# First attention: keys kept whole in HBM and loaded in whole rows; own-tile masks of query tiles 1 to 3 applied by GpSimd after the exponential

### What is the reference?

```python
k = (x @ Wk.T + bk).reshape(B, T, nh, hs).transpose(0, 2, 1, 3)      # B 4, T 512, 16 heads of 16
...
masked = jnp.where(causal[None], key_scores[:, None, :], -jnp.inf)
_, top_k_idx = jax.lax.top_k(masked, k_val)                          # k_val 64
...
logits = jnp.einsum('bhtd,bhtkd->bhtk', q, sparse_k) * scale
probs = jax.nn.softmax(logits, axis=-1)
out = jnp.einsum('bhtk,bhtkd->bhtd', probs, sparse_v)
```

### What was edited?

- Own and far keys go to one HBM tensor in the layout of the key tile. A step's keys are loaded by three DMAs with whole rows (4 heads of 768 columns), not by six in pieces of 128 and 64 columns. The stores write pieces of 128 and 64 columns. A step's key load waits for the far keys too.
- Projected columns are permuted on the host so that a partition is a (dimension, head) pair.
- The far loads of steps 0 and 1 move from ScalarE's queue to SyncE's.
- For tiles 1 to 3 the own-column mask matmul goes. ScalarE makes a 0/1 integer mask per batch, and GpSimd multiplies the bits of the exponentials with it, as integers, in place. TensorE's value matmuls wait for that product.
- In the lead-in ScalarE's fill of the selector rows goes ahead of the high parts, and VectorE's reciprocal of the later batches' deviations goes behind the second tile of step 0.

```diff
-                    part = scratch[x.b, 1, 3 - n:3, :, heads, :]
-                    sp.dma_start(own_cols(ks[x.g][at, :]),
-                                 part.rearrange("m d h (t n) -> (m d) (h t) n", n=P)).then_inc(ld[x.g], 16)
-            def load_far(x):
-
-                if x.g == 0 or x.n == 2:
-                    sp.wait_ge(s["wf"], 96 * (x.b + 1))
+            def load_keys(x):
+
+                if x.g % 2 == 0:
+                    sp.wait_ge(wr[x.g + 1], 48 * (x.b + 1))
+                sp.wait_ge(s["wf"], 96 * (x.b + 1))
                 for slot, n in runs:
-                    part = far_scratch[x.b, 3 - n:3, :, x.g * GH:(x.g + 1) * GH, :]
-                    sp.dma_start(copy_rows(ks[x.g][D * slot:D * (slot + n), :], KW)[:, :, P:KW],
-                                 part.rearrange("m d h (t n) -> (m d) (h t) n", n=SEL)).then_inc(lf[x.g], 16)
+                    part = kept_k[x.b, x.g // 2, 3 - n:3, :, x.g % 2 * GH:(x.g % 2 + 1) * GH, :]
+                    sp.dma_start(ks[x.g][D * slot:D * (slot + n), :], part.rearrange("m d h n -> (m d) (h n)")
+                                 ).then_inc(ld[x.g], 16)
...
+                    if m // 2:
+                        to = kept_k[b, m % 2, 2 - n].rearrange("d h (t n) -> (d h) t n", n=KW)[:, :, 0:P]
+                        sp.dma_start(to, copy_rows(buf[u % 4], P)).then_inc(wr[u % 4], 16)
+                    else:
+                        sp.dma_start(kept_q[b, m, n].rearrange("d h n -> (d h) n"), buf[u % 4]).then_inc(wr[u % 4], 16)
...
                     for m in range(2):
-                        sp.dma_start(far_scratch[b, 2 - n, :, m * P // D:(m + 1) * P // D, :].rearrange("d h n -> h d n"),
-                                     s[buf][:, m * TPB * SEL:(m + 1) * TPB * SEL]).then_inc(s["wf"], 16)
+                        sp.dma_start(far_place(b, n, m), copy_rows(s[buf][:, m * TPB * SEL:(m + 1) * TPB * SEL], SEL)
+                                     ).then_inc(s["wf"], 16)
...
                 bank = col_slot(col["own", x.n, t])
-                nc.tensor.matmul(s.ps[:, bank, :], c.identb[:, :],
-                                 mask_own[x.bp][:, None, t * P:(t + 1) * P].to_broadcast([P, GH, P]), start=True, stop=False)
                 if t == 0:
+                    nc.tensor.matmul(s.ps[:, bank, :], c.identb[:, :],
+                                     mask_own[x.bp][:, None, :].to_broadcast([P, GH, P]), start=True, stop=False)
...
                 pe.wait_ge(s["ex"], col["far" if t else "own", x.n, t] + 1)
+                if t:
+                    pe.wait_ge(s["msk"], 3 * x.n + t)
...
+                nc.scalar.copy(mask_own[b % 2], s.ps[:, bank, 0:P]).then_inc(s["kp"], 1)
+                nc.scalar.activation(keep[b % 2], s.ps[:, bank, P:T], ACT.Relu, bias=c.ones[:, 0:1]).then_inc(s["ex"], 1)
...
+            act.wait_ge(s["sel"], 1)
+            key_selector(0)
             for m in range(4):
                 qk_high(0, m)
-            act.wait_ge(s["sel"], 1)
-            key_selector(0)
...
-            load_far(Step(0))
-            load_far(Step(1))
...
+            def hide_unchosen(x, t):
+
+                pool.wait_ge(s["ex"], col["own", x.n, t] + 1)
+                block = copy_rows(own[(4 * x.n + t) % RING], P).bitcast(I32)
+                nc.gpsimd.tensor_tensor(block, block, keep[x.bp][:, None, (t - 1) * P:t * P].to_broadcast([P, GH, P]),
+                                        ALU.mult).then_inc(s["msk"], 1)
```

More of the change, by code:

```diff
@@ L28 @@
 I16 = mybir.dt.int16
+I32 = mybir.dt.int32
 U16 = mybir.dt.uint16
@@ L1891, in sparse_attention @@
     row, col = sparse_slots(B, LEAD, SHIFT_AT)
-    scratch = nc.dram_tensor(f"{name}_scratch", [B, 2, 3, D, H, T], BF16, kind="Internal").ap()
-    far_scratch = nc.dram_tensor(f"{name}_far_scratch", [B, 3, D, H, TPB * SEL], BF16, kind="Internal").ap()
+    kept_q, kept_k = (nc.dram_tensor(f"{name}_{n}", [B, 2, 3, D, H // 2, cols], BF16, kind="Internal").ap()
+                      for n, cols in (("kept_q", T), ("kept_k", KH)))
     sems = ["var", "sd", "dve", "pre", "hb", "hsd", "hm", "hall", "xn", "hi", "mid", "lo",
-            "wr0", "wr1", "wr2", "wr3", "ld0", "ld1", "ld2", "ld3", "lf0", "lf1", "lf2", "lf3", "wf",
-            "zero", "sel", "pool", "ks", "st", "ex", "sc", "mx", "nmd", "rp", "vs", "ov", "of", "g", "rk", "pick", "pickb",
+            "wr0", "wr1", "wr2", "wr3", "ld0", "ld1", "ld2", "ld3", "wf",
+            "zero", "sel", "pool", "ks", "st", "ex", "sc", "mx", "nmd", "rp", "vs", "ov", "of", "g", "rk", "msk", "kp", "pick", "pickb",
             "fhi", "frest", "fmid", "flo", "fz"]
@@ L1905, in sparse_attention @@
             ("hstt", NT * 6, F32), ("top", NT, F32), ("bottom", NT, F32), ("most", 1, F32), ("warm", 1, F32),
-            ("maskb", 2 * KH, BF16), ("mo", 2 * T, BF16), ("mf", 2 * 3 * P, BF16), ("ksr", T, F32), ("kcol", TPB, F32),
+            ("maskb", 2 * KH, BF16), ("mo", 2 * P, BF16), ("keep", 2 * 3 * P, I32), ("mf", 2 * 3 * P, BF16), ("ksr", T, F32), ("kcol", TPB, F32),
             ("junk", P, F32), ("eq", P, F32), ("gb", TPB * T, BF16), ("pickf", 6 * SEL, F32), ("pickh", 6 * SEL, BF16),
@@ L1925, in sparse_attention @@
         hi, mid, lo = ([s[n][:, i * T:(i + 1) * T] for i in range(4)] for n in ("hib", "midb", "lob"))
-        ld, wr, lf = ([s[f"{n}{i}"] for i in range(4)] for n in ("ld", "wr", "lf"))
+        ld, wr = ([s[f"{n}{i}"] for i in range(4)] for n in ("ld", "wr"))
         maskb = [s["maskb"][:, i * KH:(i + 1) * KH] for i in range(2)]
-        mask_own = [s["mo"][:, i * T:(i + 1) * T] for i in range(2)]
+        mask_own = [s["mo"][:, i * P:(i + 1) * P] for i in range(2)]
+        keep = [s["keep"][:, i * 3 * P:(i + 1) * 3 * P] for i in range(2)]
         mask_far = [s["mf"][:, i * 3 * P:(i + 1) * 3 * P] for i in range(2)]
@@ L1955, in far_cols, with far_place @@
             return ap.rearrange("p (t n) -> p t n", n=KW)[:, 0:3, P:KW]
+        def far_place(b, n, m):
+            return kept_k[b, m, 2 - n].rearrange("d h (t n) -> (d h) t n", n=KW)[:, :, P:KW]
         class Step:
@@ L1966, in _, with load_queries @@
             runs = ((0, 3), (3, 2), (5, 1))
-            def load(x):
+            def load_queries(x):
                 if x.g % 2 == 0:
-                    for p in range(x.g, x.g + 2):
-                        sp.wait_ge(wr[p], 48 * (x.b + 1))
+                    sp.wait_ge(wr[x.g], 48 * (x.b + 1))
                 for slot, n in runs:
[L1974 to L1977, removed]
-                    part = scratch[x.b, 1, 3 - n:3, :, heads, :]
-                    sp.dma_start(own_cols(ks[x.g][at, :]),
-                                 part.rearrange("m d h (t n) -> (m d) (h t) n", n=P)).then_inc(ld[x.g], 16)
@@ L1982, in load_far @@
-            def load_far(x):
-                if x.g == 0 or x.n == 2:
-                    sp.wait_ge(s["wf"], 96 * (x.b + 1))
+                    part = kept_q[x.b, x.g // 2, 0:n, :, x.g % 2 * GH:(x.g % 2 + 1) * GH, :]
+                    sp.dma_start(qs[x.g][D * slot:D * (slot + n), :], part.rearrange("m d h n -> (m d) (h n)")
+                                 ).then_inc(ld[x.g], 16)
[3 more added lines that the diff above has]
+                sp.wait_ge(s["wf"], 96 * (x.b + 1))
@@ L1991, in store @@
             def store(b, p):
                 u, m = 4 * b + p, QK_ORDER[p]
-                heads = slice(m % 2 * P // D, (m % 2 + 1) * P // D)
                 for n, buf, sem in ((0, hi, s["hi"]), (1, mid, s["mid"]), (2, lo, s["lo"])):
                     sp.wait_ge(sem, u + 1)
-                    part = 2 - n if m // 2 else n
-                    sp.dma_start(scratch[b, m // 2, part, :, heads, :].rearrange("d h n -> h d n"), buf[u % 4]
-                                 ).then_inc(wr[u % 4], 16)
+                    if m // 2:
[3 more added lines that the diff above has]
+                        sp.dma_start(kept_q[b, m, n].rearrange("d h n -> (d h) n"), buf[u % 4]).then_inc(wr[u % 4], 16)
@@ L2004, in store_far @@
                     for m in range(2):
-                        sp.dma_start(far_scratch[b, 2 - n, :, m * P // D:(m + 1) * P // D, :].rearrange("d h n -> h d n"),
-                                     s[buf][:, m * TPB * SEL:(m + 1) * TPB * SEL]).then_inc(s["wf"], 16)
+                        sp.dma_start(far_place(b, n, m), copy_rows(s[buf][:, m * TPB * SEL:(m + 1) * TPB * SEL], SEL)
+                                     ).then_inc(s["wf"], 16)
             store(0, 0)
             store(0, 1)
[L2010 to L2015, removed]
+            for n in range(3):
+                if n == 2:
+                    store(0, 2)
+                    store(0, 3)
+                load_queries(Step(n))
+                load_keys(Step(n))
             for n in range(STEPS):
@@ L2024, in _ @@
                         sp.wait_ge(s["st"], last + 1)
-                    load(Step(n + 3))
                     if x_.g == 1 and x_.b + 1 < B:
                         store_far(x_.b + 1)
```

(28 more changed lines are left out.)

### Where does the old version spend its time?

How to read it: one execution, slowest core, us unless ns; L and a number is a source line. 1 busy time by engine, 2 the same in 40 slices (tenths; PEclk the granted TensorE clock), 3 DMA queues, 4 the chain that set the end, 5 groups by cost and what they waited for, 6 DMA issues and landing times. The chain is left out here.

```text
span 956.3 us, 13421 instructions; the slowest of 8 cores (951.9 to 956.3 us)
## 1 busy us (share of the span) xinstructions
PE 837.5 (88%) x4824; PEld 490.5 (51%) x4833; DVE 621.6 (65%) x1328; ACT 398.0 (42%) x672; POOL 84.2 (9%) x237
## 2 busy tenths in 40 slices
PE   8997598999999998999907899989988898898786
PEld 6885356566556565444304433344465565454465
DVE  1674466677886897647987498277532688385483
ACT  1215236444433343347884537510104421546334
POOL 1001001112011120000000002020000000013000
PEclk9899799999989999999858999999999999999999
DMA  8820873764464900000001482030000020470000
GB/s 230 278 76 23 166 100 77 108 114 79 93 95 70 160 34 17 1 0 1 1 0 35 128 209 81 1 132 0 1 0 1 1 67 0 95 214 2 1 1 12
DMA packets 90981, 64.63 MB, mean 68 GB/s; under 512 B 55707, under 2 KB 82081, under 8 KB 90530
## 3 DMA queue, kind: packets, MB, share of 16 engines
q1 hardware_dynamic: 86930, 62.98, 29.8%
q10 hardware_dynamic: 3984, 0.79, 0.4%
HBM read 50.12 MB, written 13.63 MB: 67 GB/s over the span
## 5 line engine op out<-in xcount | busy, mean ns | idle before, releaser
L1275 DVE TENSOR_REDUCE a_nmf<-a_ps 128x1 f32<-128x512 f32 (+3 forms) x108 | 65.7, 664 | 21.4 <-PE a_ps L901 13.2
L2610 DVE TENSOR_REDUCE a_nmf<-a_ps 128x2 f32<-128x384 f32 (+1 forms) x112 | 63.7, 572 | 15.7 <-PE a_ps L2244 14.3
L146 PE MATMUL a_ps<-identb 128*128 128x512 bf16 x251 | 69.7, 396 | 0.8 <-PEq L104 0.8
L1667 ACT ACTIVATE a_pt<-a_ps 128x512 f32<-128x512 f32 (+1 forms) x108 | 56.7, 590 | 26.6 <-PE a_ps L913 21.1
L2925 ACT ACTIVATE a_own<-a_ps 128x512 f32<-128x512 f32 x64 | 38.2, 597 | 43.6 <-PE a_ps L2268 43.1
L898 PE MATMUL a_ps<-a_ks_,a_qs 96*128 96x512 bf16 (+3 forms) x128 | 45.5, 357 | 7.6 <-DMA a_ks_<-a_scratch 5.5
L3871 PE MATMUL m_r_ps<-m_wq,m_r_xfb 128*128 128x512 f32 x96 | 45.1, 633 | 2.5 <-DVE m_r_prod L4216 2.5
L2240 PE MATMUL a_ps<-a_maskb,identb 128*128 128x384 bf16 (+1 forms) x112 | 39.1, 349 | 7.5 <-DMA a_ks_<-a_far_scratch 5.2
L3470 PE MATMUL f0u_ps<-f0u_xfb,f_up 128*128 128x512 f32 x96 | 44.6, 629 | 0.0
L3470 PE MATMUL f0u_ps<-f0u_xfb,a_rows 128*128 128x512 f32 x96 | 42.0, 593 | 0.7 <-ACT f0u_xfb L3405 0.7
L2244 PE MATMUL a_ps<-a_ks_,a_qs 96*128 96x192 bf16 (+1 forms) x256 | 39.1, 244 | 0.0
(11 more groups left out here) (601 smaller groups left out, 1850.2 us busy)
## 6 DMA issues: line engine op xcount, KB each, us to landing
a_qs<-a_scratch SPq DMA_DIRECT2D x24, 192.0 KB, 3.8
a_ks_<-a_scratch SPq DMA_DIRECT2D x24, 192.0 KB, 4.8
a_scratch<-a_hib SPq DMA_DIRECT2D x24, 128.0 KB
a_scratch<-a_midb SPq DMA_DIRECT2D x24, 128.0 KB
a_scratch<-a_lob SPq DMA_DIRECT2D x24, 128.0 KB
a_qs<-a_scratch SPq DMA_DIRECT2D x24, 128.0 KB, 5.0
a_ks_<-a_scratch SPq DMA_DIRECT2D x24, 128.0 KB, 5.2
m_wq<-in_m_wqkv SPq DMA_DIRECT2D x1, 3072.0 KB
```

The costliest lines, as they stand in the source:

```text
L146: k.nc.tensor.matmul(s.ps[:, bank, :], c.identb[:, :], c.identb[:, None, :].to_broadcast([P, TPB, P]), start=True, stop=True)
L1275: nc.vector.tensor_reduce(nm[x.par][:, first:first + n_], scores, AX.X, ALU.max).then_inc(s["mx"], 1)
L1667: nc.scalar.activation(to, copy_rows(s.ps[:, bank, 0:heads * (T - q0)], T - q0), ACT.Exp).then_inc(s["ex"], 1)
L2610: nc.vector.tensor_reduce(nm[x.par][:, first:first + n_], copy_rows(s.ps[:, bank, 0:n_ * W], W), AX.X, ALU.max).then_inc(s["mx"], 1)
```

### How fast was the old version?

| | |
|---|---|
| time, median of 3 runs | 962.86 us (960.52 to 965.14) |
| the profiled execution: its time, its span | 958.0 us, 956.3 us |
| TensorE busy, whole span | 837.5 us (88%) |
| VectorE, ScalarE, GpSimd busy, whole span | 621.6, 398.0, 84.2 us |
| first attention's 16 steps | about 128 to 372 us of the span |
| 90 to 120 us (lead-in): TensorE busy, granted clock | 16.95 of 30 us, 0.89 and 0.74 by halves |
| 210 to 240 us: TensorE, VectorE, GpSimd busy | 30.00, 22.41, 7.08 of 30 us |
| 330 to 360 us: TensorE, VectorE, GpSimd busy | 27.82, 27.82, 6.51 of 30 us |
| longest wait of TensorE in 128 to 372 us | for VectorE's spread of the maxima into `qs`, 6.7 us in 7 times |

### Did it help?

The edit cost 2.1% of the run time.

The changed kernel takes 983.25 us (median of 4 runs, 979.91 to 983.92) against 962.94 us before (median of 4 runs in the same session, 960.52 to 965.14): ratio 1.021, 95% interval 1.019 to 1.023. That is 20.3 us slower.

A forecast was written before the change was run, and what follows sets the result against it. TensorE was taken to set the pace in the sixteen steps, with VectorE as busy from 330 to 360 us. The sum was 962.9 - 7 (matmuls) - 2 (lead-in) = 954 us, range 947 to 962.

The forecast's parts named there:

- A mask matmul taken off TensorE is worth its 0.21 us, 10 us in all, of which 7 stay: In the sixteen steps, 48 mask matmuls fewer on TensorE, 0.21 us each, save 10 us, of which 7 are kept.
- GpSimd needs 1.4 us and has 2.96, so the product costs nothing: In the steps, GpSimd's mask product takes about 1403 ns of 2.96 us available, so TensorE should rarely wait.
- the room: In the steps, the 2.96 us between the end of a tile's exponential and that tile's value matmuls.
- The keys come sooner and the lead-in gains 2 us: In the lead-in, whole rows and SyncE's queue bring the keys some microseconds sooner; 2 us are kept.
- The other side, 978 us, if the product took 3.5 us: In 48 tiles, a 3.5 us GpSimd product overruns by 0.5 us: 24 us lost, about 978 us; slower had chance 0.11.

### Why was the prediction wrong?

The prediction was 954 us, faster, and the kernel took 983 us. The main cause is a price that the sum did not hold: while GpSimd runs one of the 48 products, about 1.3 us, many of VectorE's instructions are held up, a cast of 16 columns from 0.18 to 1.16 us. With products on a buffer that nobody reads, and the masks on TensorE as before, the last 27 of the attention's 64 tiles (numbered 0 to 63; tiles 36 to 63 below) took 93.3 to 97.6 us; without the products they took 83.8 to 85.3. Over all tiles the products cost about 20 us.

- *A mask matmul taken off TensorE is worth its 0.21 us, 10 us in all, of which 7 stay.* Right in kind, too large. With the mask matmuls and the products both left out, tiles 0 to 10, 11 to 32, 32 to 36 and 36 to 63 were 1.2, 2.1, 0.7 and 1.0 us shorter by the median than in the kernel before, about 5 us. Elsewhere TensorE met its waits for VectorE, whose spread of the maxima kept it 9.1 us then, against 6.7 before.
- *GpSimd needs 1.4 us and has 2.96, so the product costs nothing.* This is the step that failed. The product took 1.37 us and TensorE waited for it once, 1.0 us. But the room was only that of the one who reads the product. GpSimd had been idle most of the time, and the sum took idle for free. The trace of the kernel before already held the sign: beside two of GpSimd's additions of 128x512, a VectorE difference of 16 columns, 0.18 us elsewhere, took 1.20 us:

```profile
301.05 2.85 POOL L2994 TENSOR_TENSOR h<-h,a_rows 128x512 f32<-128x512 f32 x2
302.04 0.66 DVE L2620 CAST a_mtb<-a_nmf 128x16 bf16<-128x16 f32 x1
...
302.73 1.20 DVE L2621 TENSOR_TENSOR a_mtb<-a_nmf,a_mtb 128x16 bf16<-128x16 f32 x1
```

  VectorE was busy 71.11 of 83.83 us in the last 27 tiles before, and 81.72 of 94.66 after, as the windows of these tiles show (before, then after; the columns are the stretch, its length, then PE, PEld, DVE, ACT and POOL busy, the granted clock, the DMA share and GB/s):

```profile
283.20:367.03 83.83, 78.97 (x818) 50.85 (x816) 71.11 (x146) 34.37 (x67) 15.45 (x46) 1.00 0.49 88
```

```profile
290.05:384.71 94.66, 83.24 (x797) 53.38 (x795) 81.72 (x148) 34.22 (x67) 48.06 (x66) 0.89 0.28 78
...
330.00:335.00 5.00, 2.26 (x27) 1.23 (x28) 4.84 (x12) 0.73 (x2) 2.63 (x8) 1.00 0.34 79
335.00:340.00 5.00, 5.00 (x47) 2.76 (x45) 4.47 (x13) 2.02 (x4) 1.26 (x1) 0.66 0.75 200
```

  VectorE grows by 10.6 us and the stretch by 10.8. Between the changed kernel and the same kernel without the products the four stretches differ by about 20 us in all (1.1, 6.9, about 1 and 11 to 13); the products that nobody reads cost 19 us over the 64 tiles, 277.7 against 258.3, at a lower clock. The Trainium skill, in GPSIMD Engine Reference, section 8, Key points, says that GpSimd shares its SBUF interfaces with VectorE, with contention for instructions "in a 2-port perf mode or with two SBUF inputs". The trace agrees for the two-input products, which grow from 952 to 1392 ns; the bf16 copy (690 to 1006 ns), the cast (250 to 591) and the one-input scaling (552 to 907) grow too, and in what mode they ran no trace here shows. Maxima from PSUM stay at 552 ns. That the products do it is shown; that the shared access is the way is argued from which instructions grow and from when they end: all 11 casts of 16 columns that started during a product ended 0.03 us behind it.
- *The sum had no term for the clock.* The stretch grew by more than TensorE's new waits. After a wait of 2.74 us that ended at 334.22 us, the granted clock from 335 to 340 us averaged 0.66, between the two levels of 2.4 and 1.2 GHz, and over the last 27 tiles it was 0.89 instead of 1.00. So TensorE is busy 83.24 us there, with 21 matmuls fewer (797 against 818), where it had been busy 78.97, and its idle time grows from 4.9 to 11.4 us. How the 10.8 us divide by cause between the waits and the clock behind them, no run here shows.
- *The keys come sooner and the lead-in gains 2 us.* It gained about 4 in the one pair of traces: the first tile's exponential starts at a median of 123.4 us instead of 127.4. That the joint load waits for the far keys was seen, but only for the lead-in. In batch 1 it cost 7.8 us, once, between the exponentials of tiles 10 and 11: the far keys of batch 1 are stored just before TensorE wants batch 1's first keys. With batch 1's own keys loaded apart, ahead of the far stores, that stretch took 5.1 us instead of 9.1 to 13.6. How much of it is made up later at full clock was not measured; at a clock of 0.81 the balance was 4 us.
- *The other side, 978 us, if the product took 3.5 us.* The time came near that figure and the direction was named, but by another cause: the product took 1.37 us.

The terms: 4 us gained in the lead-in, 5 by the matmuls, about 20 lost to the products, 8 to the late load. That makes about 19 us, as the last tile's exponential came 19.3 us later; the kernel as a whole was 20.3 us slower.

### What carries over to other kernels?

An idle engine's time is free only if the instruction put there takes nothing that a busy engine needs: look at what the busy neighbour reads and writes while it runs, not only at who waits for the result. To merge two loads is to let the earlier one wait for the later one's data; the place to look at is the batch where the two are made closest to their use, not the first. A wait that TensorE gains may also cost clock behind it: after the wait of 2.74 us the granted clock averaged 0.66.

### What did the runs show of the hardware?

A GpSimd product of 128x512 int32 elements holds a VectorE cast of 16 columns from 0.18 to 1.16 us, to the product's own end. It goes the other way too: 11 of the 48 products met a two-input or scaling instruction of VectorE that had begun before them or with them; they took 1.31 to 2.03 us instead of 1.27 and ended 1.12 to 1.13 us behind it. Not every SBUF instruction of VectorE is touched: the reduction of one fp32 tensor took 941 ns before and after, though three of its six ran beside a product, while a one-input fp32 scaling went from 552 to 907. A third fewer DMA packets for the same bytes (90981 to 61604) shortened none of the last 27 tiles: with masks on TensorE tiles 36 to 63 took 83.8 to 85.3 us with either way of loading.
